# A Mamba layer beside a mixture of experts on one core: the decays of the light scan groups in PSUM banks instead of SBUF

### What does this kernel compute?

```python
dt = softplus(...)                                # (b, l, 512)
deltaA = exp(dt[..., None] * A)                   # the decays, 16 states per channel
deltaB_u = dt[..., None] * Bm[:, :, None, :] * x[..., None]
# h[l] = deltaA[l] * h[l-1] + deltaB_u[l], along l
_, states = associative_scan(_scan_op, (deltaA, deltaB_u), axis=1)
y = sum(states * Cm[:, :, None, :], axis=-1) + x * D
y = y * z
out = x_in + y @ out_proj_w.T + moe(xn)
```

### What does the change do?

The decays of the light groups go to other places: state 0 of a group keeps `dA[:, 0]` in SBUF, and state n from 1 to 15 goes to bank `ROW[n % 2]`, which the row matmuls of group 3 use too. DVE's scan reads the same place. That is 15 units in each of groups 1, 2, 4 and 5: 60 of 128 units. Groups 0, 3, 6 and 7 keep `dA` in SBUF. ACT gets one more wait, ahead of its loop over groups 4 and 5: DVE must have copied the last row from `ROW[1]`.

```diff
+        def dA_light(n):
+            return ROW[n % 2][:] if n % NS else dA[:, 0]
...
-            def scan(g, n, j):
+            def scan(g, n, j, fall=None):
                 s = g * NS + n
                 dve.wait_ge(dA_ok, s + 1)
                 dve.wait_ge(hc_ok, s + C)
-                nc.vector.tensor_tensor_scan(H[:], dA[:, j], dbu[:, j], 0.0, ALU.mult, ALU.add).then_inc(scan_ok, 1)
+                nc.vector.tensor_tensor_scan(H[:], dA[:, j] if fall is None else fall, dbu[:, j], 0.0, ALU.mult, ALU.add).then_inc(scan_ok, 1)
...
-            def unit(g, q, j, tiles):
+            def unit(g, q, j, tiles, fall=None):
...
-                scan(g, n, j)
+                scan(g, n, j, fall)
...
-                    unit(g, c, 0, [(v + 3 * c, 3 * c % 4), (v + 3 * c + 1, (3 * c + 1) % 4)])
-                    unit(g, c, 1, [(v + 3 * c + 2, (3 * c + 2) % 4)])
+                    unit(g, c, 0, [(v + 3 * c, 3 * c % 4), (v + 3 * c + 1, (3 * c + 1) % 4)], dA_light(2 * c))
+                    unit(g, c, 1, [(v + 3 * c + 2, (3 * c + 2) % 4)], dA_light(2 * c + 1))
...
-            def decay(g, n, j):
+            def decay(g, n, j, fall=None):
...
-                nc.scalar.activation(dA[:, j], at(dt_sb, g), ACT.Exp, scale=a_neg[:, bass.ds(g, 1), bass.ds(n, 1)].rearrange(
+                nc.scalar.activation(dA[:, j] if fall is None else fall, at(dt_sb, g), ACT.Exp, scale=a_neg[:, bass.ds(g, 1), bass.ds(n, 1)].rearrange(
...
-                        decay(g + n // NS, n % NS, n % 2)
+                        decay(g + n // NS, n % NS, n % 2, dA_light(n))
...
             for m in range(NS - 2, NS):
                 row_b(m)
+            act.wait_ge(row_ok[1], NS + 1)
             with act.Fori(GH + 1, G2) as g:
```

### What does the profiler show before the change?

How to read it: one execution, slowest core, us unless ns; L and a number is a source line. 1 busy time by engine, 2 the same in 40 slices (tenths; PEclk the granted TensorE clock), 3 DMA queues, 4 the chain that set the end, 5 groups by cost and what they waited for, 6 DMA issues and landing times.

```text
span 523.8 us, 9850 instructions
## 1 busy us (share of the span) xinstructions
PE 431.6 (82%) x2116; PEld 301.0 (57%) x2116; DVE 441.6 (84%) x772; ACT 265.4 (51%) x660; POOL 315.3 (60%) x260
## 2 busy tenths in 40 slices
PE   2987986067869988889999998898989967987997
PEld 2732432011257777777778886777768744544555
DVE  5379999989997788888888887887888889999995
ACT  1235386033345565565567665555546652454561
POOL 2000787777766675677645424677767747777772
PEclk9988999555598999999999998899989997999999
DMA  8999299622298999999999997799979815333332
GB/s 283 430 425 406 77 390 399 243 101 100 100 304 260 300 321 287 293 323 315 306 302 344 325 320 240 229 314 302 310 265 307 267 60 165 105 112 104 116 112 90
DMA packets 55130, 131.65 MB, mean 251 GB/s; under 512 B 7584, under 2 KB 11680, under 8 KB 53056
## 3 DMA queue, kind: packets, MB, share of 16 engines
q1 hardware_dynamic: 48960, 114.56, 64.0%
q0 software_dynamic: 6144, 16.79, 9.9%
HBM read 88.00 MB, written 43.32 MB: 251 GB/s over the span
## 4 chain that ended last, share of the span: by engine, by line
DVE 43%; PE 20%; issue 12%; POOL 10%; DMA 6%; SPq 3%; ACT 3%; DVEq 1%; POOLq 1%; ACTq 0%
DVE bank L563 15%; POOL hp L336 7%; PE bank L985 6%; PE bank L994 5%; DMA slot_y<-x_sb 4%; DVE dbu L556 4%; PE bank L1002 3%; POOL dbu L329 2%; DVE u L375 2%; DVE hc L569 2%; DVE gt L584 2%; PE bank L977 2%; PE bank L863 1%; POOL dtu L362 1%; DVE xg L569 1%
## 5 line engine op out<-in xcount | busy, mean ns | idle before, releaser
L563 DVE TENSOR_TENSOR_SCAN bank<-dA,dbu 128x512 f32<-128x512 f32 x128 | 162.1, 1266 | 13.1 <-ACT dA L749 1.4
L329 POOL TENSOR_TENSOR dbu<-dtu,bc 128x512 f32 x80 | 101.9, 1274 | 102.4 <-DVE bank L563 91.9
L749 ACT ACTIVATE dA<-dt_sb,a_neg 128x512 f32 (+1 forms) x128 | 93.3, 730 | 70.2 <-DVE bank L563 67.3
L321 POOL DMA_INDIRECT slot_x<-x_sb,slot x64 | 69.5, 1085 | 68.8 <-DMA slot_x<-bc 49.6
L765 ACT COPY x_sb<-bank 128x256 f32<-128x256 f32 x128 | 47.7, 373 | 95.0 <-PE bank L994 54.9
L336 POOL TENSOR_TENSOR hp<-hc 128x512 f32<-128x512 f32 x41 | 78.7, 1919 | 7.1 <-DVE hc L569 7.1
L569 DVE TENSOR_TENSOR hc<-bank,bc 128x512 f32<-128x512 f32 x90 | 61.8, 687 | 15.3 <-POOL hp L336 15.0
L985 PE MATMUL bank<-x_sb,wring 128*128 128x128 f32 x512 | 70.0, 281 | 0.0
L985 PEld LDWEIGHTS bank<-x_sb,wring 128*128 128x128 f32 x512 | 64.6, 198 | 0.0
L994 PE MATMUL bank<-wring,wdt 128*128 128x256 f32 x132 | 42.3, 403 | 9.2 <-DVE wdt L587 6.5
L768 ACT COPY x_sb<-bank 128x256 f32<-128x256 f32 x128 | 48.4, 378 | 2.1 <-PE bank L977 1.9
(11 more groups left out here) (176 smaller groups left out, 726.0 us busy)
## 6 DMA issues: line engine op xcount, KB each, us to landing
wring<-w_moe SPq DMA_DIRECT2D x63, 384.0 KB, 4.5
slot_y<-x_sb SPq DMA_DIRECT2D x65, 256.0 KB, 5.0
slot_x<-bc SPq DMA_DIRECT2D x16, 1024.0 KB, 22.3
xT<-w_moe SPq DMA_DIRECT2D x32, 384.0 KB, 4.9
win<-w_moe SPq DMA_DIRECT2D x32, 384.0 KB, 4.8
bc<-bc_dram SPq DMA_DIRECT2D x8, 1024.0 KB, 16.0
xg<-slot_x SPq DMA_DIRECT2D x32, 256.0 KB, 4.8
xT<-slot_x SPq DMA_DIRECT2D x16, 256.0 KB, 4.9
```

The lines of the kernel that those rows point to most:

```text
L321: pool.indirect_dma_start(slot_x, bass.IndirectOffsetOnAxis(ap=slot[:, t * K + k:t * K + k + 1], axis=0), x_sb[:, t, :], None).then_inc(sc ...
L329: nc.gpsimd.tensor_tensor(dbu[:, j], at(dtu, g), bc[:, bass.ds(n, 1), 0].rearrange("p a l -> p (a l)"), ALU.mult).then_inc(dbu_ok, 1)
L563: nc.vector.tensor_tensor_scan(H[:], dA[:, j], dbu[:, j], 0.0, ALU.mult, ALU.add).then_inc(scan_ok, 1)
L749: nc.scalar.activation(dA[:, j], at(dt_sb, g), ACT.Exp, scale=a_neg[:, bass.ds(g, 1), bass.ds(n, 1)].rearrange("p a l -> p (a l)")).then_i ...
```

### How fast was the old version?

| what | value |
|---|---|
| median of 3 runs | 525.3 us (520.7 to 525.34) |
| the profiled execution's own time | 525.66 us |
| its span from the first to the last instruction | 523.8 us |
| share of the span in which each engine is busy | PE 82%, DVE 84%, POOL 60%, ACT 51% |
| mean granted TensorE clock | 0.921 of full speed |
| scan units of groups 1 to 5 with the expert tiles | 146 to 430 us of the span |

### What happened to the run time?

Change in run time: -0.7%.

The changed kernel takes 520.68 us in the median of 22 runs, the kernel before 523.69 us in as many. Their ratio is 0.993, with a 95% interval of 0.9904 to 0.9956; the two longest runs of the changed kernel, 523.71 and 527.11 us, count as slow ones and are left out of it. So the change gains 3 to 4 us, where the forecast was 9.0. That is clear of no change, but under the 1% (520.0 us) at which the prediction's "faster" begins, so the verdict that it held most likely, with 0.65, did not come. The time lies in the forecast range of 511 to 524 us; the size of the gain does not hold.

A forecast was written before the change was run, and what follows sets the result against it. DVE, slowed by POOL's colliding addition, bounded light pairs. With tiles limiting next, 20.5 pairs at 5.96 us save 9.2 of 131.44 us; 0.2 back outside, so 525.66 - 9.0 = 516.7 us, range 511 to 524.

The forecast's parts named there:

- The wait that goes: DVE's multiplication into `hc` waiting for POOL's addition in light pairs: 22 of 26 waits go, 12.7 of 15.0 us.
- The scans: DVE's scans: 1.4 us less from shorter ones; 60 reading PSUM cost 0.01 us more each, 0.6 us in all.
- a dear scan: Rival: DVE's scan from PSUM costs much more; with 0.40 us extra each, 531.8 us; chance 0.08.
- a change without effect: Rival: POOL's addition stays at 2.19 us because one SBUF operand of a scan suffices to collide; 526.3 us, chance 0.07.
- ACT and the new wait: ACT's decays into PSUM cost nothing (735 ns, bounded by 0.15 us either way); its added wait ends 0.33 us early.
- What is late next: In the stretches, tiles limited by DMA set the next bound: 5.96 us per pair of units instead of DVE's 5.54.
- The capacity of the DMA engines: 324 to 332 GB/s at full share; 640 KB a tile at 330 GB/s need 1.99 us, 5.96 us a pair.
- The ring of results: Two result buffers, copy to store to next copy: one turn of 7.95 us for 4 tiles, again 1.99 us each.
- The rival that the transfers take nearly all: DMA gives no more than the heavy group's share of 0.97 in the stretches; 521.4 us, chance 0.24.
- DVE's 5.54: DVE's own need per light pair without the waits, 5.54 us; reached if buffers cover the DMA lack: 512.2 us, chance 0.15.
- The base: Four stretches of light pairs before the change: 131.44 us for 20.5 pairs, 6.41 us each, from one profile.
- DVE alone: Saving if only DVE set the pace: 12.7 + 1.4 - 0.6 = 13.5 us.

The follow-up runs named there:

- second profiles: Both kernels unedited, profiled once more: kernel before 523.69 us, changed kernel 520.43 us in the median of these runs.
- The even and odd runs: Changed kernel with three result buffers, only even light-group states 2 to 14 in PSUM: 509.91 us; only odd states 1 to 15: 520.82 us.
- light ones: Both kernels loading only a third of each weight load (128 of 384 KB a tile): kernel before 521.17 us, changed kernel 509.91 us.
- the store first: Two result buffers, SP issuing each store ahead of its step's weight and token loads: kernel before 521.32 us, changed kernel 511.65 us.

### Why the prediction came out as it did

**The wait that goes: right.** 12.7 us of waits were to go; in the second profiles 13.9 went (15.6 to 1.7), and the three left belong to state 0 of groups 3, 4 and 5; the prediction kept four. The addition takes 1.27 us beside a scan with one operand in SBUF, as the rows of the multiplication into `hc` had said. The Trainium skill has this as a rule, in SBUF — State Buffer, section Who interferes with whom: a DVE instruction with two SBUF inputs contends with a GpSimd instruction that reads SBUF, one with at most one such input, outside DVE's two-port modes, doesn't. The even and odd runs agree with it, 1271 against 2183 ns.

**The scans: right, and the price of PSUM was none.** 0.01 us per scan was taken; 1231 ns against the 1233 of the earlier trace rows is no price. The rivals of a dear scan and of a change without effect fall with that. The prediction also cited the Trainium skill, Perfetto Trace Analysis, section Optimizing Scalar/DVE Operations; its estimate from that page, 65 ns more per scan, is not borne out by these 1231 ns.

**ACT and the new wait: right.** A decay takes 708 ns, 27 less than before. In the first profile after, ACT's first copy behind the new wait is released by DVE's row copy, so the margin of 0.33 us was not there; but the unit in which that falls took 4.46 us as before (4.47, from scan to scan). In the second profile PE releases that copy, as before the change. The copy in the first profile:

```profile
317.35 0.37 ACT L769 COPY x_sb<-bank 128x256 f32<-128x256 f32 x1 [1.26 <-DVE bc L647]
```

**What is late next: the right place, but mis-sized.** The term that failed is the pair of 5.96 us in the stretches. It measured 126.5 / 20.5 = 6.17 us in the first profile and 127.5 / 20.5 = 6.22 in the second. It was worked out in two ways that seemed to confirm each other, and each was off.

The capacity of the DMA engines, 324 to 332 GB/s at a full share, was the quotient of two measured columns, not a limit: with three buffers the same transfers ran at 341 GB/s with a share of 0.99, and light ones did not shorten the stretches further (117.6 us against 117.4). The trace of the kernel before has a higher rate too, 430 GB/s in transfers of 1024 KB before the scans:

```profile
13.10:26.20 13.10, 12.43 (x43) 9.33 (x42) 4.34 (x12) 3.72 (x6) 0.00 (x0) 1.00 1.02 430
```

The ring of results was read from one turn of 7.95 us. In the changed kernel the 28 turns of the four stretches take 7.4 to 9.6 us, 8.3 in the mean (first profile; in the second the mean is the same). In 22 of the 28 the next copy begins within 0.3 us of the store's landing, so the ring was tight in most turns. (Before the change it is 20 of 28; there DVE waited for the addition meanwhile, and a third buffer gave 2.2 us.) The timelines above show how a late turn stops DVE. The bound was this ring, two buffers with a store of 5 us on its way, and not a lack of bandwidth: a third buffer or another order of issue removed it with the bytes unchanged. The rival that the transfers take nearly all, 521.4 us, named the time that came out, but by the capacity, which wasn't its cause; that it came so close is luck.

**PE: read too low.** The prediction gave PE 5.48 us a pair, from one tile. Its own rows say more: PE was busy 29.52 and 34.92 us in five and six pairs, 5.8 to 5.9 a pair. With three buffers it is busy 28.38 of 28.69 us, 5.7 a pair, and a pair takes 5.73. So DVE's 5.54, the other end of the forecast, was not reached even with the ring out of the way. That PE is what bounds the pairs then is likely but not shown: no run made PE faster.

**The base: 2.3 us of the stretches' sum belonged to one execution.** 131.4 us was taken as what the 20.5 pairs cost; a second execution has 129.2, and the kernel before with three buffers, the store first or light transfers 128.9 to 129.0. Groups 1 to 5 as a whole took the same in both executions, 283.6 and 283.8 us, so the first one only had more of its waits inside the stretches. Of the 9.2 us forecast for the stretches, 2.3 were lost there, before the change is counted, and 127.5 instead of 122.2 us took another 5.3. That leaves 1.6 us, which is what the stretches gained between the second profiles (129.2 to 127.5); the other 2.2 of the stage's 3.8 us lie outside them.

**What the saving is worth where the ring allows it.** With three buffers 521.54 to 510.66, with the store first 521.32 to 511.65, with light transfers 521.17 to 509.91: 9.7 to 11.3 us. (The two with the store first ran on different chips, each beside the kernel before, which took 523.76 us on both.) The forecast for DVE alone was 13.5. The pair came down to 5.73 us in the mean, not 5.54, with PE busy nearly all of it.

A version that beats both kernels follows: the change with a third result buffer, or with the store first, about 510 to 512 us against 523.7.

What stays open is whether the changed kernel's runs spread over more than those of before. In the first set they did, 515.93 to 527.11 us against 520.7 to 525.66; in the second they did not, 517.73 to 523.27 in 12 runs against 520.63 to 526.68 in 29 of the kernel before. Turns of the ring that come out early or late would be a cause, but two profiles of each kernel are too few to show it.

### What carries over to other kernels?

When two engines are slow side by side, look at what each reads: moving one operand of the instruction that runs beside the other engine was enough here, and half of the moves did it all. Before counting on a faster engine, close every ring of buffers around it: take the time from one copy to the next into the same buffer, over many turns, and compare their mean with the new pace; one good turn promises too much. Read what another engine needs from its busy time over a whole stretch and not from one tile. And a busy share of 0.95 wasn't a full resource here: somebody waited for one transfer to land.

### What did the runs show of the hardware that was not expected?

ACT's exponential is shorter into PSUM than into SBUF, 708 against 735 ns. A scan that reads one PSUM bank and writes another costs the same as one that reads SBUF, 1231 against 1233 ns. A store issued right behind its copy lands in 4.4 us instead of 5.1 behind two loads on the same queue. And the 16 DMA engines carried 341 GB/s in transfers of 256 and 384 KB, at a share of 0.99, while four compute engines ran; the same transfers had carried 302 to 319 at 0.95.
